# Embedding gathers of a wide-and-deep model: a loop with a copied index row against gathers written out for every tile

**Trace summary.** How to read it: one execution, slowest core, us unless ns; L and a number is a source line. 1 busy time by engine, 2 the same in 40 slices (tenths; PEclk the granted TensorE clock), 3 DMA queues, 4 the chain that set the end, 5 groups by cost and what they waited for, 6 DMA issues and landing times.

```text
span 787.4 us, 14155 instructions
## 1 busy us (share of the span) xinstructions
PE 602.8 (77%) x5208; PEld 485.1 (62%) x5208; DVE 585.6 (74%) x1309; ACT 248.6 (32%) x421; POOL 516.8 (66%) x510
## 2 busy tenths in 40 slices
PE   0020989599499958979986898997799895979861
PEld 0020878499389857969975796997698643534321
DVE  6773668297568726876882677788399998999996
ACT  0082422223122221322322132231334724332373
POOL 5777777777777777777777777777113572970554
PEclk9985899799789978989997898999799998989895
DMA  9743443434354353435435343543340245829100
GB/s 330 254 94 49 84 97 37 98 38 95 56 132 96 37 152 40 98 47 140 96 36 151 40 99 69 118 96 36 125 169 1 73 169 229 311 99 345 44 0 2
DMA packets 25800, 84.29 MB, mean 107 GB/s; under 512 B 12144, under 2 KB 12544, under 8 KB 19328
## 3 DMA queue, kind: packets, MB, share of 16 engines
q0 software_dynamic: 13312, 19.20, 21.6%
q1 hardware_dynamic: 12416, 64.13, 21.2%
HBM read 57.83 MB, written 25.47 MB: 106 GB/s over the span
## 4 chain that ended last, share of the span: by engine, by line
POOL 52%; DVE 22%; issue 18%; PE 5%; DMA 1%; ACT 1%; POOLq 0%; SPq 0%; DVEq 0%
POOL nat L471 51%; DVE nat L1049 5%; DVE arena L1042 3%; DVE xT_sb L1063 2%; DVE yb L916 2%; DVE yb L904 1%; DVE h_stats L1056 1%; PE acc L1184 1%; PE acc L1185 1%; PE acc L1186 1%; DVE y_stats L922 1%; DVE yb L910 1%; DVE mx L744 1%; DMA nat<-num 1%; POOL index_slot L465 1%
## 5 line engine op out<-in xcount | busy, mean ns | idle before, releaser
L471 POOL DMA_INDIRECT nat<-table,index_slot x416 | 408.4, 982 | 135.1 <-issue 121.9
L1184 PE MATMUL acc<-xT_sb,arena 128*128 128x256 f16 x1152 | 321.4, 279 | 6.8 <-issue 6.6
L1185 PE MATMUL acc<-xT_sb,arena 128*128 128x256 f16 x1152 | 322.1, 280 | 0.0
L1186 PE MATMUL acc<-xT_sb,arena 128*128 128x256 f16 x1152 | 321.7, 279 | 0.0
L1184 PEld LDWEIGHTS acc<-xT_sb,arena 128*128 128x128 f16 x1152 | 117.0, 102 | 20.3 <-issue 7.3
L1186 PEld LDWEIGHTS acc<-xT_sb,arena 128*128 128x128 f16 x1152 | 115.5, 100 | 16.1
L1185 PEld LDWEIGHTS acc<-xT_sb,arena 128*128 128x128 f16 x1152 | 114.8, 100 | 14.0
L916 DVE SCALAR_TENSOR_TENSOR yb<-spread,vec_sb,yb 128x256 f32<-128x256 f32 x304 | 122.4, 478 | 0.0
L1206 PE MATMUL tp<-const_sb,nat 128*128 128x128 f32 x282 | 51.8, 315 | 60.9 <-DMA nat<-table,index_slot 60.2
L554 ACT ACTIVATE arena<-acc,vec_sb,iv_h 128x128 f32<-128x128 f32 x128 | 51.7, 458 | 110.0 <-PE acc L1254 110.0
L829 DVE SCALAR_TENSOR_TENSOR xT_sb<-tp,sc_x,xT_sb 128x512 f16<-128x512 f32 (+1 forms) x74 | 52.1, 721 | 44.7 <-ACT xT_sb L542 44.0
(11 more groups left out here) (221 smaller groups left out, 853.5 us busy)
## 6 DMA issues: line engine op xcount, KB each, us to landing
x_spill<-nat SPq DMA_DIRECT2D x16, 1170.0 KB, 4.9
nat<-x_spill SPq DMA_DIRECT2D x16, 1170.0 KB, 5.1
arena<-w1t SPq DMA_DIRECT2D x4, 2048.0 KB, 16.9
nat<-table,index_slot POOLq DMA_INDIRECT x416
h_spill<-arena SPq DMA_DIRECT2D x6, 1024.0 KB, 9.0
arena<-h_spill SPq DMA_DIRECT2D x6, 1024.0 KB, 7.9
xT_sb<-w2t SPq DMA_DIRECT2D x1, 2048.0 KB, 7.7
arena<-w1t SPq DMA_DIRECT2D x1, 1536.0 KB, 29.3
```

The source lines that it names most:

```text
L471: nc.gpsimd.indirect_dma_start(nat[:, s, f * E:(f + 1) * E], None, table_rows, bass.IndirectOffsetOnAxis(ap=index_slot[:, s, f:f + 1], axi ...
L1184: mm(out, w(0), x(0), start=first, stop=False)
L1185: mm(out, w(0), x(1), start=False, stop=False)
L1186: return mm(out, w(1), x(0), start=False, stop=last)
```

**Timings so far.**

- Time, median of 3 runs: 786.77 us (784.16 to 787.85)
- Span of the profiled execution: 787.4 us
- TensorE busy: 602.8 us (77%)
- VectorE busy: 585.6 us (74%)
- GpSimd busy: 516.8 us (66%)
- ScalarE busy: 248.6 us (32%)
- Chain that ended last, by engine: POOL 52%, DVE 22%, issue 18%, PE 5%

**Task.**

```python
emb = emb_tables[jnp.arange(NT)[None, :], categorical_input]
x = jnp.concatenate([emb.reshape(emb.shape[0], -1), numerical_input], axis=1)
h = _bn(relu(x @ w1.T + b1), g1, be1)
h = _bn(relu(h @ w2.T + b2), g2, be2)
h = h @ w3.T + b3
xc = x
for i in range(3):
    s = xc @ cross_alphas[i]
    xc = xc * s[:, None] + cross_bias[i] + xc
z = _bn(concatenate([xc, h], axis=1), bn_g, bn_b)
return sigmoid(z @ wf.T + bf)
```

**Change tried.** The loop on GpSimd and the copy are replaced by 16 tiles written out in the program. Each gather names its own column of `index`. The tile `index_slot`, the semaphores `s_slot` and `s_started`, and the waits on the copy are gone. All other engines' programs are the same.

```diff
@@
-        index_slot = sb("index_slot", [PT, SLOTS, NT], i32)
@@
-        s_slot = sem("s_slot")
-        s_started = sem("s_started")
@@
             pool.wait_ge(s_index, 1)
-            with pool.Fori(0, TILES // SLOTS) as i:
-                for s in range(SLOTS):
-                    if s == 1:
-                        pool.wait_ge(s_index, 2)
-
-                    pool.wait_ge(s_hi, GROUPS * (SLOTS * i + s + 1))
-                    pool.wait_ge(s_spill[s], 16 * i + 16)
-                    nc.gpsimd.tensor_copy(index_slot[:, s, :],
-                                          index[:, ds(i * SLOTS + s, 1), :].rearrange("p a f -> p (a f)")
-                                          ).then_inc(s_slot, 1)
-                    pool.wait_ge(s_slot, SLOTS * i + s + 1)
-                    pool.sem_inc(s_started, 1)
-                    for f in range(NT):
-                        nc.gpsimd.indirect_dma_start(
-                            nat[:, s, f * E:(f + 1) * E], None, table_rows,
-                            bass.IndirectOffsetOnAxis(ap=index_slot[:, s, f:f + 1], axis=0),
-                        ).then_inc(s_gath[s], 16)
-
+            for t in range(TILES):
+                s, turn_of_slot = t % SLOTS, t // SLOTS
+                if t == 1:
+                    pool.wait_ge(s_index, 2)
+
+                pool.wait_ge(s_hi, GROUPS * (t + 1))
+                pool.wait_ge(s_spill[s], 16 * turn_of_slot + 16)
+                for f in range(NT):
+                    nc.gpsimd.indirect_dma_start(
+                        nat[:, s, f * E:(f + 1) * E], None, table_rows,
+                        bass.IndirectOffsetOnAxis(ap=index[:, t, f:f + 1], axis=0),
+                    ).then_inc(s_gath[s], 16)
```

**After the run.** Run time went down by 1.7%.

The changed kernel takes 772.74 us (median of 4 runs, 772.35 to 773.52) against 786.73 us (784.16 to 787.85) of the kernel before: 14.0 us less, a ratio of 0.9831 with a 95% interval of 0.9812 to 0.985. The forecast was 775 us, with a range of 770 to 783.

What follows compares the result with a forecast made beforehand. The prediction took GpSimd's back-to-back gathers to bound the kernel while chunks run. Fifteen boundaries (11.1 us) and the first gather (0.9 us) save together 12 us, giving a forecast of 775 us, 1.5% less, range 770 to 783 us.

Steps and rivals of the forecast that it cites:

- GpSimd's gathers set the pace until the last one: On GpSimd: while chunks run, one gather starts 1.25 us after the last, 0.95 us busy and 0.30 us issue.
- the time after it stays: After the last gather's start at 553.45 us: what the gathers win should arrive at the end nearly in full.
- The sum of 12 us: On GpSimd: 11.1 us from fifteen tile boundaries and 0.9 us at the first gather, together 12 us saved.
- 15 boundaries of 0.74 us: At tile boundaries on GpSimd: gathers start 1.25 instead of 1.99 us apart without copy and wait, 11.1 us in all.
- 0.9 us at the first gather: At the start on GpSimd: 0.9 us back of the 1.23 us by which the first gather follows the copy.
- The few longer gathers should stay: Among GpSimd's 416 gathers: the few long ones, which raise the mean to 982 ns, remain; no gain or loss counted.
- The rival, that code four times as long would have to be loaded or would lengthen each gather's 0.30 us gap: On GpSimd: 0.05 us more per gather, 20.8 us, less 12 saved, about 796 us; slower by over 0.5%: chance 0.07.
- TensorE and VectorE would not take the gain: From 281 to 418 us: TensorE busy 120 of 137 us, VectorE 95; both have room for a shorter turn.

**Why the prediction was right, and what it left out.**

The main cause: in each of the 16 tiles the first gather had to wait for a copy of that tile's indices that GpSimd had only just made, and this hand-over cost 0.74 us per tile on the engine whose back-to-back gathers set the pace. Two gathers across a tile boundary started 1.98 us apart before and 1.25 us after. Two controls show it. With the loop kept and each copy moved to the middle of the tile before, the boundary fell to 1.25 us and the kernel took 775.98 us against 786.18, while the copy itself mostly cost 0.08 us. With the tiles written out but the copy and its wait kept, the boundary stayed at 1.97 us and the kernel took 784.72 us against 788.04, 0.4% less.

- The claim that GpSimd's gathers set the pace until the last one, and that the time after it stays: right. From the last gather's start to the end it is 233.9 us before and 234.9 us after.
- The sum of 12 us, 15 boundaries of 0.74 us and 0.9 us at the first gather: right in its main term. The boundaries gave 11.3 us in the two traces. The first gather started 1.4 us earlier (7.61 to 6.20 us), not 0.9: the index table was ready 0.2 us sooner in that execution, and the whole 1.23 us from the copy's start to the gather came back, of which the estimate had kept a part. In the pair of kernels with memsets in place of two of VectorE's operations it was 1.3 us.
- "The few longer gathers should stay": this step failed. Nearly all of them are long because GpSimd is held while VectorE runs an operation that reads two tensors from SBUF: the addition that opens each block of the cross statistics, and, before 90 us, the one that makes the low halves of the first layer's weights. How long differs with where in a gather that operation starts. Gathers over 1.0 us had 14.8 us beyond the usual 0.945 us before and 11.3 us after, and inside the tiles 5.0 us were saved that no term of the sum held. When the addition and the product behind it were replaced by memsets in both kernels, no long gather was left from 90 us on, and the kernels stood 13.3 us apart at the last gather instead of 17.8. This may also be why the medians moved by 14.0 us and not by 12, but how much of those 2 us is contention in the median run, and not just in the profiled one, the runs do not tell. Nothing in the prediction gave this term a sign; that it took time off, and did not add to it, was luck for the forecast.
- The page "SBUF — State Buffer" of the Trainium skill says, under "Who interferes with whom", that a VectorE instruction with two SBUF inputs contends with a GpSimd instruction that reads SBUF. The trace agrees: a gather, which reads its indices from SBUF, takes 2.07 us instead of 0.94 when it starts together with the addition, whose two inputs are in SBUF. The product and the operations behind it have one tensor in SBUF and the other, `yb`, in PSUM, and of the 36 gathers that start during the product and the 88 that start during the operations behind it none takes over 0.98 us.
- The rival, that code four times as long would have to be loaded or would lengthen each gather's 0.30 us gap: fell. The gap is 0.30 us in both, and with memsets in place of the addition and the product on VectorE the mean gather is 950 ns written out against 951 ns in the loop.
- That TensorE and VectorE would not take the gain: right. TensorE still waited 51.8 us for gathers ahead of its transposes, after 60.2 us.

**What to carry to other kernels.**

On an engine that is busy back to back, price a small helper operation by the distance between the starts of its neighbours, not by its own duration: a 0.22 us copy cost 0.74 us with a wait right behind it, and mostly 0.08 us when it was made half a tile ahead. A loop need not be written out to get that; making the copy ahead brought 10.2 of the 14 us. And when one engine's operations are longer now and then, look at what the other engines do at those moments, and at where their operands lie, before calling them constant; a change of phase alone can move the sum by some microseconds. The profile's lines name a tile but not its memory: `yb` looks like any other tile there, and only the kernel's source says that it is in PSUM.

**What the runs showed of the hardware that was not expected.**

- A gather of 0.94 us grew to as much as 2.09 us when it started together with two 128x512 operations of VectorE on SBUF operands (1.28 us together). Every held gather ended 0.80 to 0.85 us after one of VectorE's instructions had ended. It was the same with f16 operands and with f32 ones, with a tensor_tensor and with a scalar_tensor_tensor.
- GpSimd's small copy is held in the same way: 0.21 to 0.22 us as a rule, 1.04 us once in the kernel before, where it ended 0.05 us after the addition had ended, and 1.08 us at worst in the written-out kernel that kept it.
- VectorE's operations with one operand in SBUF and the other in PSUM held no gather, whatever their kind and length. In the trace before, 36 gathers started during the product (128x512), 88 during the operations behind it (128x256), and 43 during the scalar_tensor_tensor of up to 128x512 that makes the low half of x (line 829): none took over 0.98 us. The last one writes over neither of its inputs, and the addition does not either, so writing in place is not what tells the two kinds apart. No run moved `yb` to SBUF to test the operand's place alone.
- A gather can also slip by. In the trace before, between 59 and 66 us, six gathers in a row started 0.07 us after the operation on the weights; they took 0.94 to 0.95 us, and that operation 1.32 to 1.33 us in place of 1.28. Yet a gather that started 0.04 us after the addition was held until both its instructions had ended. What decides between the two stays open.
